# A token stage with its norms folded into the projection, semaphores cleared inside the next stage, and two first loads issued a stage earlier

**Profile.** One profiled execution on the slowest core, in us unless ns is written; L12 is line 12 of the kernel. 1 busy time (PEld: TensorE's weight loads), 2 busy tenths in 40 slices (PEclk: granted clock), 3 DMA queues, 4 the chain that ended last, 5 costly groups with the idle time before them and its releaser, 6 DMA issues. The chain is left out here.

```text
span 1129.8 us, 22311 instructions
## 1 busy us (share of the span) xinstructions
PE 891.1 (79%) x7790; PEld 743.3 (66%) x7790; DVE 677.7 (60%) x1672; ACT 509.6 (45%) x1111; POOL 391.5 (35%) x379
## 2 busy tenths in 40 slices
PE   0695089999996452999963999999999999956766
PEld 0353067777775442788843998999989999953334
DVE  3417668888883750221113667777777777646867
ACT  0123346666662361111113555565655656437654
POOL 2006634545441583900005535354453524200000
PEclk9978589999996555999985899999999999986769
DMA  9400000000000713554400000000000000000002
GB/s 184 122 7 0 1 2 2 1 0 0 0 0 2 239 45 101 179 181 148 143 21 16 16 1 12 1 10 6 2 8 0 6 0 0 2 1 1 1 11 70
DMA packets 33077, 43.55 MB, mean 39 GB/s; under 512 B 8944, under 2 KB 27394, under 8 KB 33028
## 3 DMA queue, kind: packets, MB, share of 16 engines
q1 hardware_dynamic: 23536, 33.67, 10.1%
q0 software_dynamic: 8256, 8.34, 2.8%
q10 hardware_dynamic: 1236, 0.91, 0.4%
HBM read 34.21 MB, written 9.04 MB: 38 GB/s over the span
## 5 line engine op out<-in xcount | busy, mean ns | idle before, releaser
L1440 ACT ACTIVATE ta_o_hi<-ps 128x276 fp32r<-128x276 f32 x256 | 98.9, 403 | 146.7 <-PE ps L1366 146.7
L1383 PE MATMUL ps<-ta_o_hi,tied_w_hi 128*128 128x276 f32 x512 | 159.5, 311 | 0.0
L1587 DVE TENSOR_TENSOR ta_o_lo<-ps,ta_o_hi 128x276 fp32r<-128x276 f32 x256 | 105.3, 445 | 88.0 <-ACT ta_o_hi L1440 87.0
L1384 PE MATMUL ps<-ta_o_lo,tied_w_hi 128*128 128x276 f32 x512 | 148.6, 290 | 0.0
L1385 PE MATMUL ps<-ta_o_hi,tied_w_lo 128*128 128x276 f32 x512 | 148.5, 290 | 0.0
L1713 POOL TENSOR_TENSOR ta_e<-ta_e,ta_rc 69x552 f32<-69x552 f32 x64 | 70.9, 1108 | 163.4 <-DVE ta_rc L1573 163.2
L1383 PEld LDWEIGHTS ps<-ta_o_hi,tied_w_hi 128*128 128x128 f32 x512 | 97.2, 190 | 5.7 <-issue 3.9
L717 POOL TENSOR_TENSOR at_e<-at_e,at_rc 69x552 f32<-69x552 f32 x64 | 69.5, 1106 | 80.8 <-DVE at_rc L675 80.8
L1384 PEld LDWEIGHTS ps<-ta_o_lo,tied_w_hi 128*128 128x128 f32 x512 | 97.3, 190 | 0.0
L1385 PEld LDWEIGHTS ps<-ta_o_hi,tied_w_lo 128*128 128x128 f32 x512 | 96.8, 189 | 0.0
L1364 PE MATMUL ps<-ta_at_hi,ta_xhi 69*128 69x276 f32 x256 | 79.0, 308 | 5.5 <-DVE H L1593 3.8
(11 more groups left out here) (257 smaller groups left out, 2122.9 us busy)
## 6 DMA issues: line engine op xcount, KB each, us to landing
w<-in_L_ffn_W SPq DMA_DIRECT2D x16, 1024.0 KB, 8.0
ex_tied_w<-in_L_attn_weight POOLq DMA_DIRECT2D x4, 1024.0 KB, 9.6
img_hi<-in_x SPq DMA_DIRECT2D x4, 576.0 KB, 11.5
expert_rows<-zero SPq DMA_DIRECT2D x4, 552.0 KB
ex_x<-expert_rows SPq DMA_DIRECT2D x8, 276.0 KB
expert_outputs<-ex_y SPq DMA_DIRECT2D x8, 276.0 KB
img_lo<-in_x SPq DMA_DIRECT2D x2, 576.0 KB, 18.2
out<-H SPq DMA_DIRECT2D x8, 144.0 KB
```

The source lines that it names most:

```text
L1383: pe.matmul(o, w_hi, o_hi, start=(g == 0 and t == 0), stop=False)
L1384: pe.matmul(o, w_hi, o_lo, start=False, stop=False)
L1440: return act.activation(dst, src, ACT.Copy)
L1587: dve.tensor_tensor(ol[g % 2][:, :, c, o:o + NT], vb[:, j, 0:CW].rearrange("p (h t) -> p h t", h=4), oh[g % 2][:, :, c, o:o + NT], ALU.sub ...
```

**Starting point.**

- median of three executions: 1132.26 us
- the profiled execution, its own time: 1131.56 us
- span in the profile: 1129.8 us
- mean granted TensorE clock: 0.879 of full speed
- TensorE busy: 891.1 us, 79%
- VectorE busy: 677.7 us, 60%
- ScalarE busy: 509.6 us, 45%
- GpSimd busy: 391.5 us, 35%

**Computes.**

```python
patches = x -> (32, 36, 768)                    # 16x16 patches
z = layernorm(patches, ln1_g, ln1_b)            # over 768
z = z @ W_proj + b_proj                         # 768 -> 256
z = layernorm(z, ln2_g, ln2_b)                  # over 256
h = concat([concat([cls, z]) + pos_emb, txt])   # 32 x 69 x 256
h = h + attention(layernorm(h))                 # 16 heads
h = h + experts(layernorm(h))                   # top-1 of 8, capacity 276, rows scattered and gathered
h = h + tied_attention(layernorm(h))            # q = k = x, values are x, then (4096 x 256)
h = h + quantised_mlp(layernorm(h))             # 256 -> 704 -> 256
```

**Patch.** The token stage is rewritten. The projection's weight is loaded first, on SyncE's queue. The first norm's gain is multiplied into the weight; the mean over the 256 outputs and the mean over the 768 inputs are subtracted from it, so that raw patches give a centred projection; the first norm's factor is applied to the projected tokens as rows made by TensorE from a diagonal. The second norm's variance is taken by ScalarE (Square) and TensorE (columns of 1/256), per group of 384 patches; positions and shift are added before the tokens are turned back, and the turned tokens are copied to H by ScalarE and VectorE in turn. Raw patches are copied to patch order by ScalarE.

The small clearing blocks go: each stage's semaphores are cleared by SyncE within the stage that follows. SyncE issues the load of the first two experts' rows at the end of the route stage, and GpSimd issues the first four gathers of the tied attention at the end of the experts stage. Tiles that both stages then need are shared with the MLP's weights (`wide`).

```diff
-def clear(nc, used):
-    with nc.Block() as block:
-        @block.sync
-        def _(sp):
-            for s in used:
-                sp.sem_clear(s)
+class Stage:
+    def clear_former(self, sp):
+        for s in self.k.former.own if self.k.former else ():
+            sp.sem_clear(s)
+    def over(self):
+        if self.k.former:
+            self.k.former.stack.close()
+        self.k.former = self
 ...
 def tokens(nc, k, ins):
         @block.sync
+            sp.dma_start(wt[:].rearrange("p (h c) e -> p h c e", h=2),
+                         ins["L0_tok_W_proj"].rearrange("(h p c) e -> p h c e", h=2, c=3)).then_inc(s_w, 16)
 ...
         @block.scalar
+            def squared(w, e):
+                act.wait_ge(s_t, 2 * w + e + 1)
+                if w >= 1:
+                    act.wait_ge(s_vr, w)
+                act.activation(sq[:, e, :], tz[w % 2][:, e, :], ACT.Square, bias=cz[:, e:e + 1]).then_inc(s_sq, 1)
+            def patch(g, w):
+                if w == 0:
+                    act.wait_ge(s_img[g], 64 if g == 0 else 32)
+                act.activation(xw[g][:, w, :].rearrange("p (r x) -> p r x", x=PIX), img[g][:, :, PIX * w:PIX * w + PIX],
+                               ACT.Copy).then_inc(s_xw[g], 1)
+            for w in range(SIDE):
+                patch(0, w)
+            patch(1, 0)
+            patch(1, 1)
+            for c in range(6):
+                xt_copy(0, c)
+                if 1 <= c < 5:
+                    patch(1, c + 1)
 ...
+            for q in range(0, NB // 2, 2):
+                act.wait_ge(s_back, q + 1)
+                act.activation(h_of(q), bk[q % 6][0:NPT, :].rearrange("p (b d) -> p b d", b=4), ACT.Copy).then_inc(s_he[0], 1)
 ...
         @block.vector
+            dve.tensor_tensor(wq[:], wt[:], over_e(g1[:]), ALU.mult).then_inc(s_wg, 1)
+            dve.tensor_reduce(wm[:], wq[:], X, ALU.add).then_inc(s_wc, 1)
+            dve.tensor_scalar(wm[:], wm[:], -1.0 / D, None, ALU.mult).then_inc(s_wc, 1)
+            dve.tensor_tensor(wq[:], wq[:], over_e(wm[:]), ALU.add).then_inc(s_wg, 1)
+            dve.wait_ge(s_cs, 1)
+            dve.tensor_tensor(wq[:], wq[:], bk[4][:, 0:D].unsqueeze(1).broadcast_to([128, FE, D]),
+                              ALU.subtract).then_inc(s_wq, 1)
+            stats(0)
 ...
+            stats(1)
+            for g in range(2):
+                dve.wait_ge(s_rs, g + 1)
+                for w in range(SIDE):
+                    i = dve.tensor_scalar(dg[g][:, w, :], k.ident[0:size[g], 0:size[g]], rs[g][:, w:w + 1], None, ALU.mult)
+                i.then_inc(s_dg, 1)
 ...
+            for w in range(1, 3):
+                for c in (1, 3, 5):
+                    xt_copy(w, c)
+                variance(w - 1)
+                normal(w - 1)
+                scaled(w, 0)
+                scaled(w, 1)
+            variance(2)
+            normal(2)
 ...
         @block.tensor
+            turn(0)
+            project(0, 0)
+            for w in range(3):
+                rstd_rows(w)
+            project(0, 1)
+            for w in range(1, 3):
+                turn(w)
+                variance(w - 1)
+                project(w, 0)
+                rstd2_rows(w - 1)
+                project(w, 1)
+            variance(2)
+            rstd2_rows(2)
+            for q in range(NB // 2):
 ...
+                for j in range(4):
+                    i = pe.transpose(bk[q % 6][0:NPT, 128 * j:128 * j + 128], zt[:, e, b + j, :], k.ident[:])
+                i.then_inc(s_back, 1)
 ...
 def route(nc, k, ins):
+            stage.clear_former(sp)
             for q in range(2):
                 sp.wait_ge(s_sc[q], 16 * G * GN // 2)
+            sp.wait_ge(weights.s_q, 1)
+            for q in range(2):
+                expert_rows(sp, k, q, q)
 ...
 def experts(nc, k, ins):
         @block.gpsimd
             tied_weights(nc, k, ins, pool, wst, s_win, s_whi, s_wlo)
+            for p in range(2):
+                tied_slots(pool, k, 0, p)
+            pool.wait_ge(k.s_ygz, 4)
+            for q in range(2):
+                pool.wait_ge(s_out[q], 16 * (NE // 2))
+            for p in range(2):
+                tied_gather(pool, k, 0, p)
         @block.sync
-            load(0, 0)
-            load(0, 1)
+            stage.clear_former(sp)
```

More of the change, by code:

```diff
@@ L61, in tokens @@
         sb = lambda n, s, d=F32: ctx.enter_context(nc.sbuf_tensor(n, s, d))
-        used = []
-        sem = lambda n: used.append(ctx.enter_context(nc.semaphore(n))) or used[-1]
+        stage = Stage(nc, k)
+        sem = stage.sem
+        two = lambda n, s, d=F32: [sb(f"{n}{i}", s, d) for i in range(2)]
+        FE = 6
+        TW = 2 * SIDE * NB
         img = [sb("img_hi", [128, ROWS, 96]), sb("img_lo", [64, ROWS, 96])]
         size = [128, 64]
[L67 to L70, removed]
-        bp = sb("tok_bproj", [128, 2])
-        g2 = sb("tok_g2", [NPT, D])
+        xw = [sb("tok_patch_hi", [128, SIDE, ROWS * PIX]), sb("tok_patch_lo", [64, SIDE, ROWS * PIX])]
+        s_xw = [sem("s_tok_patch_hi"), sem("s_tok_patch_lo")]
+        wt = sb("tok_w", [128, FE, D])
+        wq = sb("tok_w_centred", [128, FE, D])
+        wm = sb("tok_w_rowmean", [128, FE])
+        g1 = sb("tok_g1", [128, FE])
+        b1 = sb("tok_b1", [128, FE])
+        bp = sb("tok_bproj", [128, 2])
+        g2 = sb("tok_g2", [128, 2])
+        b2 = sb("tok_b2", [128, 2])
+        cc = sb("tok_shift", [128, 2])
+        cm = sb("tok_shift_mean", [128, 1])
+        cz = sb("tok_shift_centred", [128, 2])
         pos = sb("tok_pos", [NPT, D])
-        b2 = sb("tok_b2", [NPT, D])
+        posT = sb("tok_posT", [128, 2, NPT])
         cls = sb("tok_cls", [1, D])
         pos0 = sb("tok_pos0", [1, D])
+        per_pd = sb("tok_one_768th", [128, 128])
+        per_d = sb("tok_one_256th", [128, 1])
+        one = sb("tok_ones", [128, 128])
+        dg = [sb(f"tok_rstd_diag{g}", [size[g], SIDE, size[g]]) for g in range(2)]
+        s_dg = sem("s_tok_rstd_diag")
         st = [sb(f"tok_st{g}", [size[g], SIDE, 2, 6]) for g in range(2)]
@@ L79, in tokens @@
         rs = [sb(f"tok_rs{g}", [size[g], SIDE]) for g in range(2)]
-        xt = [sb(f"tok_xt{i}", [128, 6, 384]) for i in range(2)]
+        rb = sb("tok_rstd_rows", [128, 3, TW])
+        xt = two("tok_xt", [128, FE, TW])
+        tz = two("tok_z_centred", [128, 2, TW])
+        sq = sb("tok_z_squared", [128, 2, TW])
+        uz = sb("tok_z_normal", [128, 2, TW])
+        r2 = sb("tok_rstd2", [128, 9])
         zt = sb("tok_zt", [128, 2, NB, NPT])
-        st2 = sb("tok_st2", [NPT, NB, 6])
-        mv2 = sb("tok_mv2", [NPT, NB, 2])
@@ L84, in tokens @@
-        rs2 = sb("tok_rs2", [NPT, NB])
-        zn = [sb(f"tok_zn{i}", [NPT, 4, D]) for i in range(2)]
+        zero = sb("zero", [92, 6 * D])
         s_img = [sem("s_img_hi"), sem("s_img_lo")]
[L87 to L95, removed]
@@ L109, in tokens @@
-        zero = sb("zero", [92, 6 * D])
-        s_zero = sem("s_zero")
-        bk = k.bank
+        s_gb, s_col, s_w, s_pos, s_cl, s_txt, s_crow, s_cls, s_zero, s_one = (
+            sem(f"s_tok_{n}") for n in ("gain_and_shift", "columns", "w", "pos", "cls", "txt", "cls_row", "cls_stored", "zeroed", "ones"))
+        s_st, s_mv, s_ve, s_rs, s_rp, s_rb = (
+            sem(f"s_tok_{n}") for n in ("stats", "meanvar", "vareps", "rstd", "rstd_rows_ps", "rstd_rows"))
+        s_wg, s_wc, s_wq, s_c, s_cc, s_cm, s_cz, s_cs, s_pT, s_pos2 = (
+            sem(f"s_tok_{n}") for n in ("w_gained", "w_step", "w_centred", "shift_ps", "shift", "shift_mean",
+                                        "shift_centred", "colsum", "pos_turned", "pos_columns"))
@@ new lines, in tokens @@
+        s_tp = sem("s_tok_turned")
+        s_te = [sem("s_tok_xt_by_act"), sem("s_tok_xt_by_dve")]
+        s_y, s_t, s_sq, s_vr, s_v2, s_r2, s_b2, s_u, s_z, s_back = (
+            sem(f"s_tok_{n}") for n in ("y", "scaled", "squared", "var", "vareps2", "rstd2", "rstd2_rows", "normal",
+                                        "z", "tokens"))
+        s_he = [sem("s_tok_h_by_act"), sem("s_tok_h_by_dve")]
+        bk = k.bank
+        varc = lambda w: bk[3][:, 448 + 3 * w:448 + 3 * w + 3]
+        rows_bank = (6, 7, 3)
@@ new lines, in xt_by_act, with wait_xt, h_of @@
+        def xt_by_act(w):
+            return 6 + 3 * w
+        def wait_xt(eng, n):
+            w, c = n // 6, n % 6
+            if w == 0:
+                eng.wait_ge(s_te[0], c + 1)
+            elif c % 2 == 0:
+                eng.wait_ge(s_te[0], xt_by_act(w - 1) + c // 2 + 1)
+            else:
+                eng.wait_ge(s_te[1], 3 * (w - 1) + c // 2 + 1)
+        def h_of(q):
+            e, b = q // (NB // 4), 4 * (q % (NB // 4))
+            return k.H[0:NPT, b:b + 4, 128 * e:128 * e + 128]
@@ L142, in _ @@
[L142 to L146, removed]
-            for w in range(3):
[L148 to L172, removed]
+                for t, n in ((bp, "L0_tok_b_proj"), (g2, "L0_tok_ln2_g"), (b2, "L0_tok_ln2_b")):
```

(193 more changed lines are left out.)

150 lines of the change are left out of this document (70 added, 80 removed).

**Estimate beforehand.** No engine was taken as full in the token stage; waits and the second norm's 42.5 us chain bound it. Savings of 32 + 9 = 41 us, less 2 for waits: 1132.3 - 39 = 1093 us, range 1080 to 1109.

**After the run.** The edit saved 3.5% of the run time.

The changed kernel took 1091.51 us (median of four executions, 1090.17 to 1094.74), beside 1131.3 us for the kernel before (median of four): a ratio of 0.965, with a 95% interval from 0.9616 to 0.9684. The forecast was 1093 us.

The account below looks back on a forecast made before the run.

Parts of the forecast that it names:

- 2 for waits: Whole kernel: 2 us taken off the 41 us saved, for waits between the rewritten engine lists.
- its largest term: Token stage: ends near 101 us instead of 133, saving 32 us, with nearly all of the 42.5 us chain removed.
- TensorE's start: Token stage: turning starts at about 27 us instead of 36.64, once the second image tile is in and copied.
- the reason given: Token stage: the wait for statistics before the turning leaves the path; only the second image tile and its copy remain.
- The additions to TensorE's list: Token stage: first-factor rows, variance columns and second-factor rows add about 6 us to TensorE's work.
- Turning the first group: Token stage: about 10 us instead of 9, as ScalarE both copies patches and empties banks at 0.67 us each.
- the 86 forecast: Token stage: the projection ends near 86 us, 4 to 5 us earlier than 90.46.
- 8 us for scaling to normalising: Token stage, behind the projection: one group's scaling, square, variance, power and normalising take about 8 us.
- The 6 us for 16 turned groups: Token stage's tail: 16 turned groups copied out by two engines take about 6 us.
- The way to the other side: Token stage: lower TensorE clock and engine rounds cost 15 us per group, tail 10; about 1148 us; slower chance 0.02.
- The clearing blocks and the experts' rows: Stage starts: save about 1.5 us at attention and at route, 2 at the experts, 2.5 at the MLP.
- The gathers: Tied attention's start: early issue saves some 1.5 us, as the stage's end waits for GpSimd to issue all four.

**Why the prediction was right.**

The forecast, 41 us saved less 2 for waits, or 1093 us, met the measured 1091.51 us, and its largest term held: the token stage was to end near 101 us instead of 133, and ended at 104.22, 28.8 us earlier where 32 were forecast.

The main cause of the 3.5% is that the second norm's chain of eight small groups, handed between VectorE, GpSimd and ScalarE, is gone. It took 42.5 us behind the last projection; the new tail takes 16.8. With that chain alone put back the kernel took 1111.41 us, 19.9 more than the changed kernel (19.6 at the stage's end in the trace) and half of the whole gain, although TensorE's list was then 7 us shorter.

The second part was TensorE's start. It was to come near 27 us instead of 36.64, and came at 27.85. With TensorE held back until the first norm's factors were there, and nothing else changed, the kernel took 1100.9 us, 9.4 more. But the reason given, that the wait for statistics would go and only the image and its copy would be left, holds in part. The second tile's statistics and the normalised patches are off the path. The first tile's statistics are still on it: ahead of the turning TensorE has a product of the shift, which waits for VectorE, and VectorE computes that shift behind these statistics. It was ready at 27.35 us, hardly later than the patches at 27.00. That the two met was luck.

It also hangs on the order of the loads, for which the prediction had no term; the expectation ahead of the run was 3 us at most. With the projection's weight put back on the queue of the small loads and ahead of them, the kernel took 1106.27 us, 14.8 more. The gain and shift, 3 KB each, landed 15 us later. VectorE's list begins with them, and TensorE started at 42.58 us although the patches were ready at 26.61. In the kernel before, the small loads stood in that same place. Which part of it is the weight's queue and which the small loads' place in theirs was not tried apart.

The additions to TensorE's list, put at 6 us, were mis-sized: factor rows 3.10, two sets of variance columns 2.72 each and two of second factors 0.83 each are 10.2 us of busy time, 9.5 from start to start. Turning the first group was to take 10 us instead of 9. It took 8.4, and had taken 10.35 before, counted with TensorE's waits. The other groups gained 1.7 us more, mostly where TensorE used to wait between them, so the projection ended at 87.45 us, not far from the 86 forecast.

Behind the projection, 8 us for scaling to normalising were about right (7.4 us until the turning back starts). The 6 us for 16 turned groups, taken from two engines copying out, were too few: TensorE needs 8.69 us for 64 transposes, both copying engines wait for it, and the step takes 9.4 us.

The way to the other side, a lower clock and a round of the other engines in every group, did not come. The projections of the three groups took TensorE 9.8, 9.2 and 10.1 us, against 9.6, 9.9 and 10.2 before, and it waited for nothing between its first turning and its last projection. The mean granted clock of that stretch did read lower, 0.76 against 0.87. Most of that is the first group's turning, with 0.50 against 1.00, where a turning matmul of 128x128 took 0.47 us in both kernels.

The clearing blocks and the experts' rows were put at 7.5 us for four starts (1.5, 1.5, 2 and 2.5) and gave 11.1 (1.8, 2.0, 4.0 and 3.3). With the clearing blocks alone put back the kernel took 10.5 us more, and the trace shows 7.6 us of it at the starts of attention, route and MLP; at the experts they cost nothing. With the load of the experts' rows alone moved back into their stage, it took 4.7 us more, of which the trace shows 2.1 at that start.

The gathers were forecast to save 1.5 us. This step failed: at that start 2.4 us were lost. The prediction named the right wait, that the stage's end now waits for GpSimd to issue all four gathers, but counted it as smaller than the gain. The gain was small, since the early gathers still wait for the experts' last rows to be stored: the first left 0.55 us sooner. And it missed the 3.4 us from the last gather to the next stage's start. With the gathers put back alone the first addition to H came 3.3 us sooner, though the whole time, 1090.03 us, can't be told from 1091.51.

So the number owes something to errors that cancel: 3 us too many in the token stage and 4 too many at the gathers, against 3.6 too few at the other starts, the 2 taken off for waits, and some 4 us inside unchanged stages. These 4 us are no more than executions of the same instructions differ by (the MLP alone takes 113.9 to 117.5 us), and no part of the change is shown to give them.

**What to carry to other kernels.**

Look for a chain that hands small tiles between engines while none is full: recast in large tiles it was worth 20 us here, even with 7 us of extra work for TensorE. Before an engine's list begins with a small load, look at when that load lands and not only at the large one beside it, because in-order lists passed 15 us on almost in full here. Moving an issue ahead of a stage's end pays when the issuing engine is not the one that the stage's end then waits for: it paid 2.1 us on SyncE, whose two issues lay inside the 4.05 us that GpSimd needed anyway to reach the next stage, and cost 3.3 on GpSimd itself.

**What the runs showed of the hardware.**

VectorE and GpSimd held each other up in the old chain. VectorE's 36x4 operation with two inputs took 0.12 us at 88.64 us, where GpSimd was idle, and 1.87 us at 96.21, where it ended as GpSimd's 2.34 us addition did (98.08 against 98.06). GpSimd's own 36x4 operation at 98.03 then took 1.27 us, as long as VectorE's 1.21 us multiplication, and 0.22 us elsewhere. In the kernel before, the same VectorE operation had a median of 1.87 us. The Trainium skill, "SBUF — State Buffer", section "SBUF: two separate sides", describes this pair of ports as "an exclusive lock, not a bandwidth split" for a VectorE operation with two SBUF inputs against a GpSimd operation that reads SBUF; the trace agrees, 1.87 against 0.12 us.

Small loads that did not stand first on their queue were slow while the images were moving. Two of 3 KB took 5.0 and 5.3 us in the changed kernel, where they are the first on ScalarE's queue, and 13.6 and 19.8 us when issued there behind the weight, which had itself landed after 5.3 us. In the kernel before, with the same order, they took 13.8 and 20.1 us; in the changed kernel a load of 1 KB that stands third took 12.5. So waiting for the weight is not all of it. The Trainium skill, "DMA: Bandwidth & Descriptors", section "Queues, rings and completion order", says that each DMA engine takes turns between queues, a packet at a time; that would fit small pieces on one queue falling behind large ones on another, but no run here separates it from the place in the queue.

Where GpSimd's last instruction in a stage was an indirect gather, 3.4 us passed from its end to the next stage's first instruction, against 0.3 us at the starts of attention and route. At the end of the route stage GpSimd's last instruction is an indirect scatter, and with the experts' rows loaded in their own stage SyncE's first issue there came 3.5 us after it (403.19 to 406.71). A gather took 3.9 us from issue to landing and a scatter 3.5, so the end of the block may wait for it to land; this was not tried by itself.
